# Projection stage of a fused attention and MLP kernel: loop over chunks unrolled, four PSUM banks and four store slots, another order of tiles, the next norm cut into pieces

## The diff under test

All four chunks are written out, without hardware loops. A table gives the order of the 22 units of a chunk. Products go to four PSUM banks, and VectorE and ScalarE read them, and the turned operands, straight from PSUM; the staging buffers `q_raw` and `turned` are gone. The high part of a rope tile and of a plain tile is now written by ScalarE. Stores have four slots. The steps of the next chunk's norm are spread over units.

```diff
-L0_FIRST, L0_V, L1_FIRST, L1_V = 0, L0_TILES, L0_TILES + V_UNITS, L0_TILES + V_UNITS + L1_TILES
+UNIT_ORDER = ((VAL0, 0), (VAL0, 1), (ROPE, 0), (ROPE, 1), (ROPE, 2), (ROPE, 3), (PLAIN, 0), (ROPE, 4), (PLAIN, 1),
+              (ROPE, 5), (PLAIN, 2), (ROPE, 6), (PLAIN, 3), (ROPE, 7), (PLAIN, 4), (ROPE, 8), (PLAIN, 5), (ROPE, 9),
+              (PLAIN, 6), (PLAIN, 7), (VAL1, 0), (VAL1, 1))
+PLAIN_INPUT = {(VAL0, 1): (0, 1), (ROPE, 0): (2, 3)}
+MLP_INPUT = {(PLAIN, k): (k,) for k in range(KT)}
+STATS = {(ROPE, 1 + t): t for t in range(TT)}
+NORMS = {(ROPE, 5 + t): t for t in range(TT)}
+SQUARES = {(PLAIN, 2 + t): t for t in range(TT)}
+NEXT_INPUT = {(PLAIN, 6): (0, 1), (PLAIN, 7): (2, 3)}
+PJ = 4
+PARTS = 4
...
-        pj = psum("pj", [P, 2, CH])
+        pj = psum("pj", [P, PJ, CH])
...
 # TensorE
+            for ch in range(NCH):
+                for unit in UNIT_ORDER:
+                    if unit == (VAL0, 0):
+                        pe.wait_ge(split_done, job_no(ch, XN, KT))
+                    if unit == (PLAIN, 0):
+                        pe.wait_ge(split_done, job_no(ch, X1, KT))
+                    if unit[0] in (ROPE, PLAIN):
+                        features(ch, unit)
+                    else:
+                        values(ch, unit)
+                    if unit == (VAL0, 0):
+                        turn(ch, True)
+                    if unit == (ROPE, 9) and ch + 1 < NCH:
+                        turn(ch + 1, False)
...
 # ScalarE
-                for dst in (y[:, n % 4], operand_tile(xs, n)[0]):
-                    if xs:
-                        cp = nc.scalar.activation(dst, tp[:, k], ACT.Copy, scale=(ln1, ln2)[w][:, k:k + 1])
-                    else:
-                        cp = nc.scalar.copy(dst, tp[:, k])
+                    cp = nc.scalar.activation(operand_tile(kind, k)[0], tp[:, k], ACT.Copy,
+                                              scale=(ln1 if kind == X1 else ln2)[:, k:k + 1])
...
-                nc.scalar.copy(qs[:, q % 2], pj[:, u % 2]).then_inc(proj_read, 1)
+            def plain_high(ch, t):
+                u = unit_no(ch, (PLAIN, t))
+                act.wait_ge(proj_done, u + 1)
+                slot = parts_slot(tile_no(ch, (PLAIN, t)))
+                nc.scalar.copy(parts[:, slot, HI], pj[:, u % PJ]).then_inc(plain_hi, 1)
+            def rope_high(ch, t):
+                r = rope_no(ch, t)
+                act.wait_ge(rope_sum, r + 1)
+                slot = parts_slot(tile_no(ch, (ROPE, t)))
+                nc.scalar.copy(parts[:, slot, HI], qc[:, r % 3]).then_inc(rope_hi, 1)
...
 # VectorE
-                nc.vector.tensor_tensor(lo, y[:, n % 4], f32(hi), ALU.subtract).then_inc(split_done, 1)
+                if kind == XN:
+                    low = nc.vector.tensor_tensor(lo, tp[:, k], f32(hi), ALU.subtract)
+                else:
+                    low = nc.vector.scalar_tensor_tensor(lo, tp[:, k], (ln1 if kind == X1 else ln2)[:, k:k + 1], f32(hi),
+                                                         ALU.mult, ALU.subtract)
...
-                nc.vector.tensor_tensor(qc[:, t % 3], qs[:, s], cos[:, bass.ds((ch % 2) * CH, CH)], ALU.mult).then_inc(cos_done, 1)
+                nc.vector.tensor_tensor(qc[:, r % 3], pj[:, u % PJ], cos[:, (ch % 2) * CH:(ch % 2 + 1) * CH], ALU.mult).then_inc(cos_done, 1)
...
-                nc.vector.tensor_copy(parts[:, s, HI], qc[:, t % 3]).then_inc(rope_hi, 1)
...
-                nc.vector.tensor_copy(parts[:, s, HI], qs[:, s]).then_inc(plain_hi, 1)
...
 # GpSimd
             for ch in range(NCH):
                 for t in range(L0_TILES):
                     rope_sin(ch, t)
                     if t:
                         rope_low(ch, t - 1)
+                    if ch + 1 < NCH and t >= L0_TILES - TT:
+                        residual(ch + 1, t - (L0_TILES - TT))
                 rope_low(ch, L0_TILES - 1)
-                if not last:
-                    residual(ch + 1)
```

More of the change, by code:

```diff
@@ L185 @@
 V_UNITS = 2
-UNITS = TILES + 2 * V_UNITS
-L0_FIRST, L0_V, L1_FIRST, L1_V = 0, L0_TILES, L0_TILES + V_UNITS, L0_TILES + V_UNITS + L1_TILES
-XN_JOBS, XS_JOBS = KT, 2 * KT
-JOBS = XN_JOBS + XS_JOBS
+ROPE, PLAIN, VAL0, VAL1 = "rope", "plain", "val0", "val1"
+UNIT_ORDER = ((VAL0, 0), (VAL0, 1), (ROPE, 0), (ROPE, 1), (ROPE, 2), (ROPE, 3), (PLAIN, 0), (ROPE, 4), (PLAIN, 1),
[7 more added lines that the diff above has]
+NEXT_INPUT = {(PLAIN, 6): (0, 1), (PLAIN, 7): (2, 3)}
+UNITS = len(UNIT_ORDER)
+AT = {unit: n for n, unit in enumerate(UNIT_ORDER)}
+TILE_ORDER = tuple(unit for unit in UNIT_ORDER if unit[0] in (ROPE, PLAIN))
+TILE_AT = {unit: n for n, unit in enumerate(TILE_ORDER)}
+XN, X1, XH = range(3)
+JOBS = 3 * KT
 NORM_STEPS = 12
+PJ = 4
+PARTS = 4
 def project_block(nc, ins, scr, w0, w1, wp, v0, v1, ident, xin, x_loaded):
@@ L221, in project_block @@
         ht = sb("ht", [P, 2, 2, CH], F32R)
-        qs = sb("q_raw", [P, 2, CH])
         qc = sb("q_cos", [P, 3, CH])
         qr = sb("q_rot", [P, 2, CH])
-        parts = sb("q_parts", [P, 2, 2, CH], F32R)
-        pj = psum("pj", [P, 2, CH])
+        parts = sb("q_parts", [P, PARTS, 2, CH], F32R)
+        pj = psum("pj", [P, PJ, CH])
         tp = psum("tp", [P, KT, CH])
@@ L252, in project_block, with job_no, operand_tile, unit_no @@
         plain_lo = sem("plain_lo")
-        q_stored = [sem(f"q_stored{n}") for n in range(2)]
+        q_stored = [sem(f"q_stored{n}") for n in range(PARTS)]
         block = ctx.enter_context(nc.Block())
[L256 to L272, removed]
+        def job_no(ch, kind, k):
+            return ch * JOBS + kind * KT + k
+        def operand_tile(kind, k):
+            if kind == XH:
+                return ht[:, k % 2, HI], ht[:, k % 2, LO]
+            x = xnt if kind == XN else x1t
+            return x[:, HI, k], x[:, LO, k]
+        def unit_no(ch, unit):
+            return ch * UNITS + AT[unit]
+        def tile_no(ch, unit):
+            return ch * TILES + TILE_AT[unit]
+        def values_no(ch, unit):
+            return ch * 2 * V_UNITS + (V_UNITS if unit[0] == VAL1 else 0) + unit[1]
+        def rope_no(ch, t):
+            return ch * L0_TILES + t
         @block.sync
@@ L291, in chunk @@
[L291 to L306, removed]
-                        residual_store(ch + 1)
@@ L321, in h_store, with x_load @@
[L321 to L329, removed]
+            def x_load(ch):
+                sp.wait_ge(resid_stored, 16 * ch)
+                sp.dma_start(xin[:], ins["x"][ch * CH:(ch + 1) * CH].rearrange("(t p) n -> p t n", p=P)).then_inc(x_loaded, 16)
@@ new lines, in tile_store @@
+            def tile_store(ch, unit):
+                kind, t = unit
+                b, col, slot = ch // 2, (ch % 2) * CH, tile_no(ch, unit) % PARTS
+                if kind == ROPE:
+                    sp.wait_ge(rope_lo, rope_no(ch, t) + 1)
+                    s, m = (t // (NQ0 // 2), t % (NQ0 // 2)) if t < NQ0 else (t - NQ0, 0)
+                    dst, rows = (scr["q0"], NH0 * D0) if t < NQ0 else (scr["k0"], NKV * D0)
+                    dst = dst[b * rows + m * P:b * rows + (m + 1) * P, s, :, col:col + CH]
+                else:
+                    sp.wait_ge(plain_lo, ch * L1_TILES + t + 1)
+                    dst, m = (scr["q1"] if t < L1_TILES // 2 else scr["k1"]), t % (L1_TILES // 2)
+                    dst = dst[b * H + m * P:b * H + (m + 1) * P, :, col:col + CH]
+                sp.dma_start(dst, f32(parts[:, slot])).then_inc(q_stored[slot], 16)
@@ new lines, in h_store @@
+            def h_store(ch, k):
+                sp.wait_ge(split_done, job_no(ch, XH, k) + 1)
+                sp.dma_start(scr["h"][:, :, k, ch * CH:(ch + 1) * CH], f32(ht[:, k % 2])).then_inc(h_stored[k % 2], 16)
+            residual_store(0)
+            for ch in range(NCH):
+                for unit in UNIT_ORDER:
+                    if unit == (VAL0, 0) and ch + 1 < NCH:
+                        x_load(ch + 1)
+                    if unit in TILE_AT:
+                        tile_store(ch, unit)
+                    for k in MLP_INPUT.get(unit, ()):
+                        h_store(ch, k)
+                    if unit == (PLAIN, 7) and ch + 1 < NCH:
+                        residual_store(ch + 1)
@@ L331, in _ @@
             sp.wait_ge(resid_stored, 16 * NCH)
+            for n in range(PARTS):
+                sp.wait_ge(q_stored[n], 16 * NCH * TILES // PARTS)
             for n in range(2):
-                sp.wait_ge(q_stored[n], 16 * NCH * TILES // 2 + 16)
-                sp.wait_ge(h_stored[n], 16 * NCH * KT // 2 + 16)
+                sp.wait_ge(h_stored[n], 16 * NCH * KT // 2)
         @block.tensor
@@ L377, in values @@
                 mm.then_inc(proj_done, 1)
[L379 to L383, removed]
-                        turn(ch, True)
[L385 to L391, removed]
-                        turn(ch + 1, False)
[L393 to L399, removed]
+            turn(0, False)
+            for ch in range(NCH):
```

(207 more changed lines are left out.)

193 lines of the change are left out of this document (52 added, 141 removed).

## The program it belongs to

```python
x  = hidden_states                    # (2, 1024, 512), 2048 tokens
xn = layernorm(x)
# attention 0: 32 heads of 16 in two sets, 8 key/value heads; q and k of both sets are turned by rope
q, k, v = xn @ wq.T, xn @ wk.T, xn @ wv.T          # 1024 + 256 + 128 columns
q, k = q * cos + rotate_half(q) * sin, k * cos + rotate_half(k) * sin
# attention 1 (16 heads of 32), its input normed by rms and ln1
x1 = rmsnorm(xn) * ln1_w
q1, k1, v1 = x1 @ Wq.T, x1 @ Wk.T, x1 @ Wv.T       # v1 is folded with Wo and A into 256 columns
# MLP input
h  = rmsnorm(xn) * ln2_w
out = x + attention0(q, k, v) @ wo.T + (xn + mlp(h, attention1(q1, k1, v1)))
```

## Where the time went without the edit

| | before |
|---|---|
| time, median of three | 2363.81 us |
| profiled execution, its own time | 2362.7 us |
| span of its records | 2360.9 us |
| mean granted clock of TensorE | 0.964 |
| TensorE busy over the span | 2170.0 us (92%) |
| TensorE busy from 150 to 200 us | 36.40 of 50 us, granted clock 0.86 |
| TensorE busy from 200 to 250 us | 49.72 of 50 us, granted clock 1.00 |
| VectorE, ScalarE, GpSimd busy from 150 to 200 us | 45.91, 15.10, 29.97 us |
| DMA from 150 to 200 us | share 0.43, 160 GB/s |

### Its profile

How to read it: one execution, slowest core, us unless ns; L and a number is a source line. 1 busy time by engine, 2 the same in 40 slices (tenths; PEclk the granted TensorE clock), 3 DMA queues, 4 the chain that set the end, 5 groups by cost and what they waited for, 6 DMA issues and landing times. The chain is left out here.

```text
span 2360.9 us, 42742 instructions
## 1 busy us (share of the span) xinstructions
PE 2170.0 (92%) x16776; PEld 1449.5 (61%) x16776; DVE 1497.4 (63%) x1933; ACT 1048.4 (44%) x1900; POOL 255.2 (11%) x217
## 2 busy tenths in 40 slices
PE   3798796999999999999999999999976999999999
PEld 3677674655555555555555555555565888888887
DVE  4877874677777777777777766666235444334443
ACT  3343341266666666666666665556611111111010
POOL 1533531000000000000000000000000111111111
PEclk9898897599999999999999999999987999999999
DMA  5344436333333333332223454350082000000001
GB/s 181 143 158 163 151 152 171 42 47 47 47 47 47 47 45 47 45 44 44 44 42 45 81 112 96 84 115 9 11 341 65 27 28 20 7 27 27 27 1 71
DMA packets 96872, 173.81 MB, mean 74 GB/s; under 512 B 31706, under 2 KB 44634, under 8 KB 95722
## 3 DMA queue, kind: packets, MB, share of 16 engines
q1 hardware_dynamic: 96708, 171.50, 29.9%
HBM read 108.47 MB, written 61.15 MB: 72 GB/s over the span
## 5 line engine op out<-in xcount | busy, mean ns | idle before, releaser
L1152 ACT ACTIVATE att_probs<-att_scores_t 128x512 f32<-128x512 f32 x1440 | 786.2, 601 | 465.6 <-PE att_scores_t L1061 345.4
L998 PE MATMUL att_scores<-att_k_stack,att_q_stack 48*128 48x512 f32 (+5 forms) x1920 | 705.2, 420 | 44.2 <-DVE att_neg_tops L1193 19.8
L1048 PE MATMUL att_scores_t<-att_q_stack,att_k_stack 50*128 50x512 f32 (+5 forms) x1920 | 719.2, 423 | 10.3 <-ACT att_probs L1152 10.2
L1190 DVE TENSOR_REDUCE att_neg_tops<-att_scores 128x2 f32<-128x1024 f32 x480 | 564.7, 1220 | 103.8 <-PE att_scores L998 59.3
L1048 PEld LDWEIGHTS att_scores_t<-att_q_stack,att_k_stack 50*128 50x128 f32 (+1 forms) x1920 | 349.2, 188 | 254.9 <-ACT att_probs L1152 173.1
L1193 DVE TENSOR_REDUCE att_neg_tops<-att_scores 128x8 f32<-128x1024 f32 x240 | 293.9, 1224 | 195.1 <-PE att_scores L1011 189.3
L998 PEld LDWEIGHTS att_scores<-att_k_stack,att_q_stack 48*128 48x128 f32 (+1 forms) x1920 | 354.3, 192 | 101.7 <-DVE att_neg_tops L1190 41.2
L1099 PE MATMUL att_out<-att_probs,att_v_stack 128*32 128x512 f32 (+3 forms) x3840 | 385.5, 497 | 0.0
L1658 PE MATMUL ps_gate_up<-ht_all,win 128*128 128x512 f32 x1536 | 365.3, 390 | 16.0 <-DVE win L1734 16.0
L1011 PE MATMUL att_scores<-att_masks 64*128 64x128 bf16 (+1 forms) x2304 | 352.9, 226 | 0.0
L1061 PE MATMUL att_scores_t<-att_masks 64*128 64x128 bf16 (+1 forms) x2304 | 347.0, 225 | 0.0
(11 more groups left out here) (131 smaller groups left out, 1756.8 us busy)
## 6 DMA issues: line engine op xcount, KB each, us to landing
q_parts<-q_parts SPq DMA_DIRECT2D x48, 512.0 KB, 2.7
att_q_stack<-q_parts SPq DMA_DIRECT2D x192, 128.0 KB
k_parts<-q_parts SPq DMA_DIRECT2D x24, 512.0 KB, 3.0
att_k_stack<-k_parts SPq DMA_DIRECT2D x192, 64.0 KB
att_q_stack<-q_parts SPq DMA_DIRECT2D x24, 512.0 KB
att_k_stack<-k_parts SPq DMA_DIRECT2D x24, 512.0 KB
h_parts<-ht SPq DMA_DIRECT2D x16, 512.0 KB, 3.3
ht_all<-h_parts SPq DMA_DIRECT2D x2, 4096.0 KB, 24.1
```

Of the source, the lines that this page charges most:

```text
L998: mm = nc.tensor.matmul(ps_s[:, bank_s + j, to:to + width], q, k, start=True, stop=diagonal is None)
L1048: mm = nc.tensor.matmul(ps_t[:, n % BANKS, to:to + width], k, q, start=True, stop=diagonal is None)
L1152: nc.scalar.activation(probs[:, (NS * g + s) % PROBS, map_of(g, s, e)], ps_t[:, n % BANKS], ACT.Exp, scale=layer_of(g).scale).then_inc(exp ...
L1190: nc.vector.tensor_reduce(tops[:, par, maps, to], ps_s[:, bank:bank + 2], AX.X, ALU.max, negate=True).then_inc(freed, 1)
```

## Forecast, written ahead of the run

The prediction took TensorE to become the projection's bound, at 66.6 us a chunk and 266.6 us for four. It summed 336.4 - 266.6 - 2.7 - 8 + 1 = 60 us of gain, so 2304 us, range 2294 to 2324.

## Timing with the edit

Faster: a run takes 2.8% less time than it did.

The changed kernel took 2295.42 us, the median of four runs (2293.62 to 2303.25), against 2362.97 us before (again the median of four): 67.55 us less, ratio 0.9721 with a 95% interval of 0.9698 to 0.9744. The forecast was 2304 us, range 2294 to 2324.

What follows compares the result with a forecast made beforehand.

Steps and rivals of the forecast that it cites:

- TensorE becomes the bound, 66.6 us a chunk: Projection: at full clock TensorE's matmul tiles, value units and turns take 66.6 us a chunk; the other engines lie under that.
- The prediction's 70 us put down to waits and low clock: Projection: of TensorE's 336.4 us, about 70 us are waits and the lower clock that follows them.
- VectorE as what stands behind the waits, with the product sitting out GpSimd: Rope tiles: VectorE needs nearly 5 us each, its cosine product (1.78 us) sitting out GpSimd's low part (1.60 us).
- its route to a slower kernel: VectorE stalls behind GpSimd, in-order waits chain up, a rope and plain pair takes 10 us: about 2430 us; slower 0.03.
- plain tiles do not give VectorE quiet: Projection: plain tiles, where GpSimd rests, alternate with rope tiles; VectorE then needs some 45 to 57 us of a chunk.
- Four waits of 8 us for the last MLP operand: Projection: TensorE waits four times 8 us for an operand the plain tiles don't need; the plain operand is made first.
- 8 us were kept for waits inside the chunks: Projection: 8 us kept for waits, as in each chunk's first four rope tiles, GpSimd needing about 3.2 us against 2.84.
- 2.7 us were kept for the slow clock of the first tiles: Projection's start: 2.7 us of the gain held back for the slow clock of the first tiles (8.53 us for two).
- The start came 3.3 us earlier, not 1: Projection's start: 1 us gained, as the first split has half the copies.
- Attention stays as it is: After the projection: attention and MLP were taken to stay as they are.

## Looking back

### Why the prediction was right, and what in it was off

**The main cause.** Before, a rope tile took VectorE and GpSimd 4.95 us against TensorE's 2.84, because the two engines took turns. An operation of VectorE with both inputs in SBUF, or its cast from SBUF, did not run beside an operation of GpSimd. Of VectorE, product, add, cast and low part take 0.69, 0.67, 0.43 and 0.68 us where nothing holds them up, and GpSimd's two operations 1.3 us each: 5.1 us by this estimate, if one follows the other. In these lines of the kernel before, the cast at 162.22 us starts behind GpSimd's product with sin, the cosine product at 163.92 us behind GpSimd's low part:

```profile
161.54 1.57 POOL L677 TENSOR_TENSOR q_rot<-q_rot,sin 128x512 f32<-128x512 f32 x1 [1.37 <-DVE q_rot L584]
162.22 1.17 DVE L603 CAST q_parts<-q_cos 128x512 fp32r<-128x512 f32 x1 [0.26 <-DVE q_cos L594]
...
163.54 1.61 POOL L683 TENSOR_TENSOR q_parts<-q_cos,q_parts 128x512 fp32r<-128x512 f32 x1 [0.43 <-DVE q_parts L603]
163.92 1.78 DVE L583 TENSOR_TENSOR q_cos<-q_raw,cos 128x512 f32<-128x512 f32 x1
```

The change takes three of VectorE's four operations out of that: product and low part read PSUM and then run beside GpSimd (product 1492 ns mean before, 688 after), and the cast went to ScalarE. In the second chunk's first run of rope tiles the products now start every 2.80 us, TensorE's own pace, and the products of the projection take 267.6 us (53.0 to 320.6) instead of 336.4.

VectorE's busy time in a chunk fell from 66.2 to 47.6 us, but that number alone does not explain the gain: 66.2 was already under the 67.4 us that a chunk takes now, and with the rope tile's cast alone moved to ScalarE it was 48.3 us in a chunk of 82.8. What held TensorE back, as the traces read, was the time from one rope tile to the next, ten in a row, with two banks and two staging slots to take up the lag. In the changed kernel with the old order of tiles a rope tile again took mostly 3.9 to 4.5 us, and four banks took up most of that lag.

That it needs both the reads from PSUM and the high parts on ScalarE, the runs showed. In the kernel of before, with the rope tile's cast moved to ScalarE alone, the time fell by 5.5 us: a tile still took 4.75 us, with VectorE idle for 2.1 of them behind ScalarE's cast and copies. With the cast behind ScalarE's copies it fell by 8 us: VectorE's low part then waited for GpSimd in the cast's place and rose from 0.68 to 1.75 us. In the changed kernel, the high parts put back on VectorE cost 47 us of the 67.55, and the copy of rope tiles through SBUF put back cost 23 us. The old order of tiles, with the steps of the next norm moved to fit it, cost 11 us, and two banks instead of four about 10. Unrolling alone brought nothing (ratio 0.9996, 0.9986 to 1.0006). These shares overlap and don't sum to the gain. Not shown is what the four store slots, the next norm in pieces or the turned operands' reads from PSUM bring, as no run takes one of them alone, nor what reads from PSUM would bring alone in the kernel of before.

The Trainium skill, SBUF — State Buffer, sections "SBUF: two separate sides" and "Who interferes with whom", states that a VectorE instruction with two SBUF inputs contends with a GpSimd instruction that reads SBUF, one with at most one SBUF input and no 2-port mode does not, and that the first to start holds the shared pair of ports for the whole instruction; the trace agrees: 0.69 us for the product from PSUM across two GpSimd instructions, 1.78 from SBUF behind one.

**TensorE becomes the bound, 66.6 us a chunk.** Right: the second and third chunks took 67.4 us from start to start, at a granted clock of 1.00, with 1.4 us of waits each. The prediction's 70 us put down to waits and low clock were there to be had: 68.8 came.

**VectorE as what stands behind the waits, with the product sitting out GpSimd.** Right as the cause before, but the relief was in part put in the wrong place. The prediction named the high parts' move to ScalarE, the order of tiles and the plain operand made first, and did not count the reads from PSUM among it; its route to a slower kernel even had VectorE stall behind GpSimd for each product from PSUM. The products never did: all 40 took 0.68 to 0.69 us. The adds did, and by more than before: 1355 ns mean against 778, as the alternating order puts most adds behind the start of GpSimd's low part. In the old order of tiles an add takes 835. So plain tiles do not give VectorE quiet, as the prediction had it; they give both engines time: a pair takes TensorE 5.6 us, of which GpSimd needs 2.6.

**Four waits of 8 us for the last MLP operand, as a cost that the plain tiles need not bear.** Not shown. With the split jobs of the kernel of before put in another order and nothing else, those of the plain operand first, it took 10.4 us more (ratio 1.0046): the MLP jobs then ran into their two store slots, and ScalarE was blocked for 60 us in all.

**The terms that were mis-sized.** The forecast gave the stage 60 us; it ended 72.1 us sooner, at 320.6 instead of 392.7 us. Four terms make up the 12 us. The work of TensorE was put at four times 66.6 us; it was about 262 us, 4.5 less, as tiles follow each other every 2.80 us and not 2.84 (66.0 us busy in a whole chunk) and the last chunk has no turn for a next one. 8 us were kept for waits inside the chunks, as in the first four rope tiles; there were none in those, and 4.2 elsewhere (1.2 us at each of three turns for the next norm's last piece, 0.2 for its scaled form). 2.7 us were kept for the slow clock of the first tiles; it cost about 1.3 (the first chunk took 68.5 us, with one wait of 1.2). The start came 3.3 us earlier, not 1: 1.9 us of wait for the last low part instead of 4.2, and the turn ahead of it 1 us earlier.

**"Attention stays as it is."** Missed by 4 us. Attention's loads are issued when the stage's last store has landed and every engine is done. Before, the last plain tile was split and stored while TensorE still made values, and loads began 1.0 us after its last matmul; now ScalarE waits for a store slot ahead of that tile, the tile is split at 320.4 us, and the loads begin at 325.5 us, 4.9 us after the last matmul. So 72.1 us at the stage's end are 68.2 at attention's first matmul, against a median gain of 67.55. The forecast of 2304 us was met to 8.6 us, and 2295.42 lies only 1.4 us inside its range; that it lies inside is in part luck, as attention's later start took back 4 of the stage's 12 us (without that, by an estimate, some 2291 us, below the range).

### What to carry to other kernels

Count VectorE and GpSimd as one queue for operations of VectorE that read both inputs from SBUF (and for its cast from SBUF), and look for those whose time doubles when they start behind the other engine; letting such an operation read its product from PSUM takes it out of that queue and drops a staging copy too. Taking one operation out of a queue that two engines share may move the wait to the next one in it: 0.43 us of real work was all that left VectorE with the cast (a cast of the same size takes that where GpSimd rests), though the profile showed 1.14. An engine's busy time under the bound is not enough: with VectorE busy for 48 us of a chunk, TensorE still needed 83, as each tile waited its turn in two in-order queues. When a stage's end is handed on by its last store, the last tile's path to that store counts, and not TensorE's last matmul.

### What the runs showed of the hardware beyond that

At the start of attention TensorE runs at a granted clock of 0.50, its level of 1.2 GHz, though it is busy nearly throughout (26.8 of the first 30 us before), and how long differs from one profiled execution to the next. Before, the clock rose about 58 us after attention's first matmul, after the change about 70 us; in four of the experiments it was 56 to 69 us, with attention the same in all. Windows of 10 us, the same distance from attention's first matmul (columns: window, length, busy us and instructions of TensorE, its weight loads, VectorE, ScalarE, GpSimd, granted clock, DMA share, GB/s), first before, then after:

```profile
456.67:466.67 10.00, 10.00 (x87) 5.40 (x86) 4.82 (x5) 4.52 (x9) 0.00 (x0) 0.58 0.01 2
466.67:476.67 10.00, 9.92 (x108) 5.43 (x107) 8.40 (x14) 7.11 (x14) 0.00 (x0) 1.00 0.00 0
```

```profile
388.46:398.46 10.00, 10.00 (x75) 5.29 (x72) 4.80 (x4) 3.91 (x8) 0.00 (x0) 0.50 0.01 2
398.46:408.46 10.00, 10.00 (x71) 4.92 (x70) 4.81 (x4) 5.01 (x9) 0.00 (x0) 0.50 0.00 0
408.46:418.46 10.00, 10.00 (x88) 4.58 (x88) 8.23 (x13) 6.31 (x13) 0.00 (x0) 0.96 0.10 25
```

By an estimate from these windows, 12 us more at half the clock make 6 us. The whole stretch from attention's first matmul to the end took 8.5 us longer, and lay between 1953.8 and 1962.7 us over all the profiled executions, those of the experiments among them; where the other 2.5 us come from isn't shown. This fits that the profiled execution after the change, at 2303.25 us, is the slowest of its four, while the other three took 2293.62 to 2295.67. Only that one was profiled, so whether the projection has a part in the difference stays open.
